# A cond-attention and scan kernel on one core: set-up sums with swapped operands, two PSUM tiles in other banks, and a few prologue steps at other slots

## The diff under test

The `_dcoef` sums are made in two stages: for each weight, four multiplies with the squared styles (32 columns) stationary and 512 columns of squared weights moving write four partial sums to four quarters of the partitions of ps0 or ps1; ScalarE copies these to SBUF; four multiplies with the copy stationary and a constant `fold` matrix (32 columns) moving add the quarters and turn the result. The column sums of w_x are first reduced over the chunks by VectorE. The waits of PE, ACT and POOL for the end of the set-up are gone, x's first tile is loaded ahead of the five weights, and its layer norm stands in VectorE's set-up. `c0`, `c1` and `proj` are in ps2, ps3 and ps2, and `pv` is in ps0. In the prologue, v's copy on ScalarE moves from slot 7 to slot 8 (behind slot 8's convolution start and tanh), and the transposes of p2 and p3 from slot 11 to slot 9.

```diff
--- before.py
+++ after.py
@@ -30,10 +30,10 @@
 BANKS = {
     "pa": [("q", L_ATT), ("xr0", L_INN), ("v", L_ATT), ("g1", L_SCAN), ("out", L_OUT)],
     "pi": [("k", L_ATT), ("xr1", L_INN), ("g0", L_SCAN), ("u", L_ATT), ("w", L_ATT)],
-    "ps0": [("s0", L_ATT), ("vT", L_ATT), ("p0", L_ATT), ("c0", L_INN), ("proj", L_INN)],
-    "ps1": [("s1", L_ATT), ("p1", L_ATT), ("c1", L_INN), ("xnT", L_LN)],
-    "ps2": [("x1oT", L_SCAN), ("s2", L_ATT), ("coefT", L_COEF), ("z0", L_OUT), ("p2", L_ATT), ("pv", L_ATT)],
-    "ps3": [("x1T", L_INN), ("s3", L_ATT), ("z1", L_OUT), ("p3", L_ATT)],
+    "ps0": [("s0", L_ATT), ("vT", L_ATT), ("p0", L_ATT), ("pv", L_ATT)],
+    "ps1": [("s1", L_ATT), ("p1", L_ATT), ("xnT", L_LN)],
+    "ps2": [("x1oT", L_SCAN), ("s2", L_ATT), ("coefT", L_COEF), ("z0", L_OUT), ("p2", L_ATT), ("c0", L_INN), ("proj", L_INN)],
+    "ps3": [("x1T", L_INN), ("s3", L_ATT), ("z1", L_OUT), ("p3", L_ATT), ("c1", L_INN)],
 }
 BANK = {name: bank for bank, held in BANKS.items() for name, _ in held}
 SOFTMAX = (2, 3, 0, 1)
@@ -41,6 +41,11 @@
 
 def active(i, lag):
     return 0 <= i - lag < NB
+
+
+def early(i):
+
+    return i < L_SCAN
 
 
 def held_before():
@@ -152,13 +157,16 @@
             return ap.rearrange("p (m t) -> p m t", m=n)
 
 
-        squares = [ring[:, 2 * i:2 * i + 2, :].rearrange("p r c -> p (r c)") for i in range(2)]
+        squares = [ring[:, 2 * i:2 * i + 2, :].rearrange("p r c -> p (r c)") for i in range(3)]
         cond_sq = gate[:, 0:2 * HM * NB]
         cond_t = z_t[:].rearrange("p m t -> p (m t)")[:, 0:2 * HM * NB].rearrange("p (k b) -> p k b", b=NB)
         ones = xb[0][:, 0:P]
         w_xdt, w_dt = xb[1][0:DS, :], xb[2][0:DS, 0:DS]
         wg, wb = zb[:, 0:CM * 48], xc[:].rearrange("p m t -> p (m t)")[:, 0:CM * 48]
         dco = xn_tok[:, 0:5 * P]
+        parts = [prob[:, i].rearrange("p m t -> p (m t)") for i in range(2)]
+        wg_sum, wb_sum = xr[:, 0, 8:56], xr[:, 1, 8:56]
+        fold = xr[:, 2, 8:40]
 
         s_misc = sem("small_inputs_loaded")
         s_w5 = [sem(f"w5_{i}_loaded") for i in range(5)]
@@ -167,12 +175,14 @@
         s_wout = sem("w_out_loaded")
         s_zero = sem("constants_set")
         s_sq = sem("squares_ready")
+        s_pt = sem("dcoef_parts_in_psum")
+        s_pk = sem("dcoef_parts_kept")
+        s_red = sem("w_x_chunks_summed")
         s_dc = sem("dcoef_sums_in_psum")
         s_dcv = sem("dcoef_sums_kept")
         s_sqrt = sem("sqrt_ready")
         s_a0 = sem("tanh_a_log_ready")
         s_dtw = sem("dt_weights_in_psum")
-        s_wgb = sem("w_x_scaled")
         s_wsum = sem("column_sums_in_psum")
         s_set = sem("setup_step_done")
         s_table = sem("setup_done")
@@ -226,7 +236,7 @@
         s_tg = sem("tanh_gate_ready")
         s_z = sem("z_ready")
         s_out = sem("result_stored")
-        MISC = 8
+        MISC = 9
 
         block = ctx.enter_context(nc.Block())
 
@@ -243,12 +253,12 @@
         @block.sync
         def _(sp):
             for dst, name in ((cond_t, "cond_t"), (cvec[:], "cvec"), (w_x[:], "w_x"), (w_xdt, "w_xdt"), (w_dt, "w_dt"),
-                              (small[:], "small"), (ident[:], "ident"), (mask[:], "mask")):
+                              (small[:], "small"), (fold, "fold"), (ident[:], "ident"), (mask[:], "mask")):
                 sp.dma_start(dst, a[name]).then_inc(s_misc, 16)
+            sp.dma_start(x_tok[:], a["x"][0]).then_inc(s_x, 16)
+            sp.dma_start(s1_res[:], a["cond"][0:1, 0:H].broadcast_to([P, H])).then_inc(s_x, 16)
             for i in range(5):
                 sp.dma_start(w5[:, i], a["w5"][:, i]).then_inc(s_w5[i], 16)
-            sp.dma_start(x_tok[:], a["x"][0]).then_inc(s_x, 16)
-            sp.dma_start(s1_res[:], a["cond"][0:1, 0:H].broadcast_to([P, H])).then_inc(s_x, 16)
             sp.dma_start(w_in[:], a["w_in"]).then_inc(s_win, 16)
             for j, name in enumerate(("ln_g_row", "ln_b_row", "d_row")):
                 sp.dma_start(rows[:, j, :], a[name].broadcast_to([P, CI])).then_inc(s_rows, 16)
@@ -334,15 +344,14 @@
         def _(pool):
             nc.gpsimd.memset(half_n[:], -0.5).then_inc(s_zero, 1)
             nc.gpsimd.memset(half_p[:], 0.5).then_inc(s_zero, 1)
-            pool.wait_ge(s_table, 1)
-            pool.wait_ge(s_rows, 48)
-
             def layer_norm(s, n):
                 if s == 1:
                     pool.wait_ge(s_x, (n + 1) * 32)
                     nc.gpsimd.tensor_tensor(x_tok[:], x_tok[:], s1_res[:], ALU.mult).then_inc(s_xs, 1)
                 if s == 3:
                     pool.wait_ge(s_mv, n + 1)
+                    if n == 0:
+                        pool.wait_ge(s_zero, 3)
                     nc.gpsimd.tensor_scalar(rstd[:, 0:1], mv[:, 1:2], EPS_IN, 1.0, ALU.add, ALU.mult).then_inc(s_ve, 1)
                     pool.wait_ge(s_ve, n + 1)
                     nc.gpsimd.tensor_tensor(rstd[:, 1:2], rstd[:, 0:1], half_n[:], ALU.pow).then_inc(s_rs, 1)
@@ -382,6 +391,8 @@
 
             def scanned(s, j):
                 if s == 15:
+                    if j == 0:
+                        pool.wait_ge(s_rows, 48)
                     pool.wait_ge(s_xnl, 16 * (j + 1))
                     nc.gpsimd.tensor_tensor(zb[:], zb[:], rows[:, 2, :], ALU.mult).then_inc(s_dx, 1)
 
@@ -413,15 +424,20 @@
         def _(act):
             act.wait_ge(s_misc, 16 * MISC)
             nc.scalar.activation(cond_sq, cond_t.rearrange("p k b -> p (k b)"), ACT.Square).then_inc(s_sq, 1)
-            for w in range(5):
-                act.wait_ge(s_w5[w], 16)
-                if w >= 2:
-                    act.wait_ge(s_dc, w - 1)
-                nc.scalar.activation(squares[w % 2], w5[:, w].rearrange("p k o -> p (k o)"), ACT.Square).then_inc(s_sq, 1)
+            for w in range(6):
+                if w < 5:
+                    act.wait_ge(s_w5[w], 16)
+                    if w >= 3:
+                        act.wait_ge(s_pt, w - 2)
+                    nc.scalar.activation(squares[w % 3], w5[:, w].rearrange("p k o -> p (k o)"), ACT.Square).then_inc(s_sq, 1)
+                if w:
+                    act.wait_ge(s_pt, w)
+                    if w >= 3:
+                        act.wait_ge(s_dc, w - 2)
+                    nc.scalar.activation(parts[(w - 1) % 2], bank[f"ps{(w - 1) % 2}"][:], ACT.Copy).then_inc(s_pk, 1)
             act.wait_ge(s_dcv, 5)
             nc.scalar.activation(dco, dco, ACT.Sqrt).then_inc(s_sqrt, 1)
             nc.scalar.activation(a_coef[:], small[:, 1:2], ACT.Tanh).then_inc(s_a0, 1)
-            act.wait_ge(s_table, 1)
 
             def update(step):
                 buf = step % XBUF
@@ -442,7 +458,7 @@
                     kept("xnT", n, flat(xn_t[:]), bank["ps1"][:])
                 if s == 3:
                     kept("k", n, flat(k_t[:]), bank["pi"][:])
-                if s == 7:
+                if s == (8 if early(n + L_ATT) else 7):
                     if n:
                         act.wait_ge(*filled("pv", n - 1))
                     kept("v", n, v_tok[:], bank["pa"][:])
@@ -485,7 +501,7 @@
                     if m:
                         act.wait_ge(s_xst, 64 * m)
                     for hh in range(2):
-                        kept(f"c{hh}", m, xn_tok[:, H * hh:H * hh + H], bank[f"ps{hh}"][:])
+                        kept(f"c{hh}", m, xn_tok[:, H * hh:H * hh + H], bank[BANK[f"c{hh}"]][:])
 
             def coefficients(s, c):
                 if s == 1:
@@ -535,6 +551,16 @@
 
         @block.vector
         def _(dve):
+            def layer_norm(s, n):
+                if s == 3:
+                    dve.wait_ge(s_xs, n + 1)
+                    nc.vector.bn_stats(stat[:], x_tok[:]).then_inc(s_st, 1)
+                    dve.wait_ge(s_st, n + 1)
+                    nc.vector.bn_aggr(mv[:], stat[:]).then_inc(s_mv, 1)
+                if s == 4:
+                    dve.wait_ge(s_rs, n + 1)
+                    nc.vector.tensor_scalar(x_tok[:], x_tok[:], mv[:, 0:1], rstd[:, 1:2], ALU.subtract, ALU.mult).then_inc(s_xn, 1)
+
             count = [0]
 
             def step_done(ins):
@@ -550,16 +576,21 @@
             step_done(nc.vector.tensor_copy(w_x[:, :, 2 * DS:3 * DS], chunks(bank["pi"][:, 96:96 + CM * DS], CM)))
             for dst, col in ((wg, 5), (wb, 6)):
                 step_done(nc.vector.tensor_tensor(chunks(dst, CM), w_x[:], cvec[:, :, col:col + 1].to_broadcast([P, CM, 48]), ALU.mult))
-            nc.vector.memset(mv[:], 0.0).then_inc(s_wgb, 1)
+            for dst, whole in ((wg_sum, wg), (wb_sum, wb)):
+                nc.vector.tensor_reduce(dst, chunks(whole, CM).rearrange("p k c -> p c k"), AX.X, ALU.add).then_inc(s_red, 1)
+            layer_norm(3, 0)
             dve.wait_ge(s_wsum, 1)
             step_done(nc.vector.tensor_scalar(proj[:], bank["pi"][:, 0:48], 1.0 / CI, None, ALU.mult))
             step_done(nc.vector.tensor_tensor(w_x[:], chunks(wg, CM), proj[:, None, :].to_broadcast([P, CM, 48]), ALU.subtract))
```

(84 more changed lines are left out.)

## The computation

```python
def _dcoef(weight, style):
    return rsqrt(einsum('oi,bi->bo', square(weight), square(style)) + EPS_DM)

def L0(x, styles):                    # S = 128 tokens, H = 512, 16 heads of 32
    s1, s2 = styles[:, :H], styles[:, H:]
    x = x * s1[:, None, :]
    x = (x - mean(x)) * rsqrt(var(x) + EPS_IN)
    q_dc, k_dc, v_dc = _dcoef(q_weight, s1), _dcoef(k_weight, s1), _dcoef(v_weight, s1)
    w_dc, u_dc = _dcoef(w_weight, s2), _dcoef(u_weight, s2)
    q, k = heads(x @ Wq.T * q_dc), heads(x @ Wk.T * k_dc)
    v_flat = (x @ Wv.T) * v_dc * s2
    attn = softmax(q @ k.T * scale)
    return (attn @ heads(v_flat)) @ Ww.T * w_dc + v_flat @ Wu.T * u_dc

def L1(x, t_emb):                     # D_INNER = 1024, D_STATE = 16
    xr, gate = split(x @ W_in.T)
    xc = silu(conv(xr + t_emb) + b_conv)
    xn = layernorm(xc) * ln_g + ln_b
    Bm, Cm, dt = split(xn @ W_xproj.T)
    dt = tanh(dt @ W_dt.T + b_dt) * 0.01
    Ad, Bd = 1 - dt * tanh(A_log), Bm * minimum(norm(xn), 1)
    h = clip(h * Ad + Bd * xn, -10, 10)          # one step for each token
    y = Cm . h + D * xn
    return y * silu(gate) @ W_out.T

x = x + L0(x, cond);  x = x + L1(x, cond)
```

## Baseline

| what | value |
| --- | --- |
| time, median of 3 | 2245.18 us (2242.28 to 2249.01) |
| profiled execution: time, span | 2244.72 us, 2242.9 us |
| PE busy | 1960.3 us (87%) |
| DVE busy | 1683.2 us (75%) |
| ACT busy | 1158.1 us (52%) |
| POOL busy | 560.0 us (25%) |
| granted TensorE clock, mean | 0.947 |
| DMA in the first 56 us | 253 GB/s, busy 6 tenths |

### One profiled run, no edit

The page is one execution under the profiler, slowest core; times in us unless marked ns, Lnnn a source line. Parts: engine busy times, 40 slices in busy tenths (PEclk is TensorE's granted clock), DMA queues, the critical chain, the costliest instruction groups (busy, mean ns, idle before and its releaser), DMA issues.

```text
span 2242.9 us, 36862 instructions
## 1 busy us (share of the span) xinstructions
PE 1960.3 (87%) x13872; PEld 1364.0 (61%) x13872; DVE 1683.2 (75%) x2838; ACT 1158.1 (52%) x2411; POOL 560.0 (25%) x486
## 2 busy tenths in 40 slices
PE   8687888889999999999999999999999977676776
PEld 7577777776666666666666666666667642222222
DVE  0355546568889888888888888888888787777674
ACT  2133334336666555555555666566556554555543
POOL 0111121122322333222222222332232222212121
PEclk9998999899999999999999999999999998888888
DMA  6010011137676767677776666676766678999995
GB/s 253 29 34 30 30 56 32 30 80 195 185 197 181 192 179 191 178 190 189 189 186 176 190 174 181 185 199 185 193 179 186 173 200 220 241 242 237 230 237 143
DMA packets 127873, 369.97 MB, mean 165 GB/s; under 512 B 27072, under 2 KB 28096, under 8 KB 126800
## 3 DMA queue, kind: packets, MB, share of 16 engines
q1 hardware_dynamic: 127696, 367.61, 61.6%
HBM read 333.21 MB, written 34.34 MB: 164 GB/s over the span
## 4 chain that ended last, share of the span: by engine, by line
PE 56%; issue 18%; DVE 14%; ACT 8%; POOL 3%; DMA 1%; SPq 0%; POOLq 0%; ACTq 0%; DVEq 0%
PE pi L800 18%; PE pa L800 10%; PE pa L923 8%; PE pa L807 5%; DVE ring L599 5%; PE py L896 4%; PE ps L793 4%; DVE xc L684 4%; PE ps L877 2%; ACT xc L476 2%; ACT prob L457 2%; PE ps L848 2%; PE ps L825 2%; PE pa L781 2%; DVE x_t L653 1%
## 5 line engine op out<-in xcount | busy, mean ns | idle before, releaser
L599 DVE CUSTOM_DVE_ANT_0 ring<-ring,xb,top 128x1024 f32<-128x1024 f32 x512 | 734.4, 1434 | 55.5 <-ACT xb L432 44.5
L432 ACT ACTIVATE xb<-xb,bq 128x1024 f32<-128x1024 f32 x512 | 585.9, 1146 | 316.9 <-DMA xb<-xn_d 273.0
L896 PE MATMUL py<-ring,c_bd 128*32 128x512 f32 x2048 | 278.4, 666 | 125.8 <-DVE ring L599 125.8
L800 PE MATMUL pi<-xn_t,w 128*128 128x128 f32 x2048 | 266.4, 294 | 27.0 <-DVE xn_t L622 24.8
L800 PEld LDWEIGHTS pi<-xn_t,w 128*128 128x128 f32 x2048 | 261.7, 210 | 40.2 <-DVE xn_t L622 27.5
L355 POOL TENSOR_TENSOR prob<-prob,rinv 128x512 f32<-128x512 f32 x128 | 134.2, 1052 | 600.4 <-DVE rinv L646 600.4
L684 DVE SCALAR_TENSOR_TENSOR xc<-xr,cvec,xc 128x128 f32<-128x128 f32 x768 | 261.3, 406 | 0.5 <-ACT xc L476 0.5
L923 PE MATMUL pa<-w_out,z_t 128*128 128x512 f32 x512 | 247.9, 632 | 0.2 <-ACT z_t L436 0.2
L896 PEld LDWEIGHTS py<-ring,c_bd 128*32 128x32 f32 x2048 | 57.6, 115 | 268.7 <-issue 177.3
L457 ACT ACTIVATE prob<-ps,nmax 128x128 f32<-128x128 f32 x512 | 177.7, 356 | 2.3 <-DVE nmax L641 2.3
L923 PEld LDWEIGHTS pa<-w_out,z_t 128*128 128x128 f32 x512 | 99.9, 205 | 125.4 <-issue 125.4
(11 more groups left out here) (126 smaller groups left out, 2955.2 us busy)
## 6 DMA issues: line engine op xcount, KB each, us to landing
xb<-xn_d SPq DMA_DIRECT2D x512, 512.0 KB, 5.5
xn_d<-xn_tok SPq DMA_DIRECT2D x128, 128.0 KB
zb<-xn_d SPq DMA_DIRECT2D x32, 512.0 KB, 5.3
x_tok<-in_x SPq DMA_DIRECT2D x32, 256.0 KB, 2.6
s_res<-in_cond SPq DMA_DIRECT2D x32, 256.0 KB, 4.4
s_res<-in_x_t SPq DMA_DIRECT2D x32, 256.0 KB, 8.1
x_d<-thg SPq DMA_DIRECT2D x128, 64.0 KB
x_o<-x_d SPq DMA_DIRECT2D x32, 256.0 KB, 4.8
```

Source lines behind the costliest of these rows:

```text
L432: nc.scalar.activation(xb[buf][:], xb[buf][:], ACT.Copy, scale=bq[e % 2][:, s:s + 1]).then_inc(s_u, 1)
L599: nc.vector._custom_dve(bass.dve_ops.TENSOR_ADD_SAT, out=ring[:, entry(j, s), :], in0=ring[:, entry(j, s - 1), :], in1=xb[step % XBUF][:], ...
L800: last = nc.tensor.matmul(bank[BANK[name]][:, P * m:P * m + P], weights[:, k, col + P * m:col + P * m + P], src[:, k, :], start=(k == 0), ...
L896: last = nc.tensor.matmul(py[32 * col:32 * col + 32, H * half:H * half + H], c_bd[j % 2][:, s, :], ring[:, entry(j, s), H * half:H * half ...
```

## Forecast, written ahead of the run

It took ScalarE to bound the new set-up, and nearly gapless TensorE work with one stop to bound a full iteration; 2245.2 - 36 (set-up) - 12 (full iterations) - 3 (prologue) = 2194 us, range 2181 to 2207 us.

## Measured

Change in run time: -3.4%.

The changed kernel takes 2166.16 us (median of 4, 2166.02 to 2170.38) against 2243.73 us before (2241.66 to 2249.01): ratio 0.9655, 95% interval 0.9634 to 0.9677, so 77.6 us or 3.4% faster.

The account below looks back on a forecast made before the run.

Parts of the forecast that it names:

- the price of a full iteration: Full iterations: 0.5 to 0.6 us less in each of 22, 12 us together.
- The stop itself: TensorE's 2.26 us wait in a full iteration: with c0 in p2's bank it starts one copy, about 0.6 us, earlier.
- the projection's result (proj): Full iterations: holds the bank of the scan's next transposes, released at 1275.5 us, before the quad ending at 1279.3 us; no new wait.
- The set-up: Start of the kernel: last sum at about 28 us, first q at about 33 us instead of 69.81 us; 36 us less.
- ScalarE becomes the limit: Set-up: squares plus the added copy on ScalarE set the pace, about 2.5 us a weight, an estimate.
- the large multiplies: Set-up: four multiplies with 32 stationary columns per weight, about 0.95 us, half of the scan's 1.92 us for eight.
- the small ones: Set-up: four small multiplies per weight, 1.75 us, a quarter of the old sum's 7.02 us.
- the assumed 11 us: Set-up: the new chain begins at 11 us, as x now lands first.
- The prologue: Nine early iterations: 0.6 us gained from the bank, about 0.3 us lost at u; net 0.3 us each, 3 us.
- the late copy of v: Prologue: v's copy behind the tanh makes u wait for two turns and v's; u starts about 0.3 us later.
- The sum: Whole kernel: 2245.2 - 36 - 12 - 3 = 2194 us.

## Looking back

### Why the prediction was wrong: the steps that held, and the one that was missing

Measured: 77.6 us less, 2166.16 us; forecast: 51 us less, 2194 us.

**The main cause of the outcome** is two things, each shown by a run of its own. The new set-up lets the first item begin 37.4 us earlier in the trace (69.16 to 31.73 us); alone it took 27.5 us off the time. The new list of banks, alone, took 39.1 us off. In the last 19 full iterations that list gave 29.1 us: 11.4 us by a stop of TensorE that is 0.6 us shorter, and 17.7 us by TensorE's clock, which fell to 1.2 GHz behind that stop in 11 of these 19 iterations before and in none after. Most of what the two leave over is from the two moved slots of the prologue, 7.3 us.

**The step that failed is the price of a full iteration.** The prediction multiplied the 0.6 us by which the stop gets shorter by 22 iterations, 12 us, and took the work behind the stop as unchanged; its rows came from an iteration of 59.07 us. Of the last 19 full iterations before, 11 took about 60.67 us, because the work behind the stop (the multiply of probabilities and v, and the first half of the output's) took 6.28 us in place of 4.64 us, at a granted clock of 0.55 in its first 2 us. The change made all 58.47 us, and the full iterations gave 30.8 us. That the idle stop makes the clock fall, and not the banks' order, was shown with the old banks and 16 unused transposes in the stop: 0.36 us of the wait is left, every full iteration from item 13 on takes 59.07 us, and the kernel takes 2225.59 us beside 2242.49 us, 16.9 us less for more work. 11 iterations of 1.6 us are 17.6 us. The Trainium skill, page "TensorE: Matmul & The Clock Gate", section "HAM oscillation", describes such a pattern in another kernel: TensorE waits for a transfer in every turn of a loop, falls back to the half clock and pays for it each time. The traces agree in part: the clock fell at this place in 11 of 19 iterations and not in each, and cost 1.64 us a time.

**The stop itself** was forecast at 0.5 to 0.6 us in each full iteration, since the transposes of the inner block (c0 first) would wait for the first of VectorE's two copies and no longer for both. The stop went from 2.26 us to 1.66 us and the shorter kind of iteration from 59.07 us to 58.47 us: right in mechanism and in size. So was that the projection's result (proj), which now holds the bank of the scan's transposes, costs nothing: it is released at 1268.0 us, and the scan's group of multiplies ahead of those transposes in TensorE's order starts at 1269.83 us.

**The set-up** was forecast at 36 us less and measured at 37.4 us, partly by luck. The last sum ended at 29.2 us (forecast 28) and the first q began at 32.35 us (forecast 33). The forecast that ScalarE becomes the limit, at 2.5 us a weight, did not follow from its own prices: 0.95 us for the large multiplies and 1.75 us for the small ones make 2.7 us for TensorE. It came true (2.49 us) because the small ones took 1.08 us. They had been priced as a quarter of the old sum of 7.02 us, which ran at the slow rate of a launch's start. The new set-up ran at that rate too in two of five profiled executions: there TensorE was the limit at 3.7 us a weight, and the first item began 31.1 us earlier, not 37.4. The squares also began at 13.7 us and not at the assumed 11 us. And 4.4 us of the 37.4 are given back in the first iteration, which waits for the second item's style rows until 43.8 us. With the waits for the end of the set-up put back, the first item began 7.7 us later; the 5.7 us in the time (2171.89 us) are not clear of noise.

**The prologue** was forecast at 3 us less and gave 10.6 us, or 15.0 us from the second item on. Two errors lie in it, of opposite sign. The same half clock was left out: before, PE (TensorE's multiplies) was busy for 0.98 of the 6.30 us ahead of the multiply u, and u, which began at a clock of 0.50, took 6.45 us where the equal multiply w took 3.64 us. With the eight transposes of p2 and p3 in that wait the clock rises earlier, and u takes 3.6 to 5.1 us; with these transposes alone put back the kernel took 2174.34 us, 8.2 us more. And the late copy of v was put at 0.3 us an iteration, but u starts 1.3 us later behind v's multiply (11.2 us, was 9.9); with v's copy alone put back the kernel took 2154.11 us, 12 us less than the changed one. That part of the change works against the rest: it joins PE's waits to 4.6 us, within which the clock had fallen, while waits of 2.65 and 1.80 us with 1.5 us of work between them left it at 2.4 GHz in all but one of the iterations from item 4 to 11.

**The sum**: at the mark of the last item the changed kernel was 78.8 us ahead, for 51 us forecast. The excess of 27.8 us is 18.8 us in the full iterations (30.8 for 12), 7.6 us in the prologue (10.6 for 3) and 1.4 us in the set-up. Behind that mark the profiled execution was 4.5 us longer than before, and the medians lie 4.2 us (after) and 1.0 us (before) below the profiled executions: 78.8 - 4.5 + 4.2 - 1.0 = 77.5, the measured 77.6 us but for rounding.

The parts run alone (27.5 and 39.1 us) lack 11 us of the 77.6. At the last item's mark they lack 9.2 us. Of these, 1.9 us are there at the second item's mark, where the profiled set-ups differ. The other 7.4 us arise from item 2 to 11, where the moved slots, which were in neither run, are worth 7.3 us beside the banks alone (390.9 and 383.6 us).

**What stays open**: why TensorE keeps the slow rate until about 20 us in some launches and until 42.5 us in others of the same set-up; and why the same stop of 2.26 us costs the clock in 11 iterations and not in the other eight.

### What to carry to other kernels

When a change shortens or fills a stop of TensorE, price it with the work behind the stop too: read the granted clock there, and compare the length of many iterations, not of one, since the clock may fall in some of them only (11 of 19 here). Equal groups with unequal lengths (32 instructions in 6.45 us here, in 3.64 us there) are the sign of it in the chain of waits. Work that is needed anyway is the best filling for the longest wait; but a copy moved so that two short waits become one long one can cost more than its own delay: with the early transposes kept and the copy of v left in its old slot, this kernel is 12 us faster than as changed. A row from the first microseconds of a launch is no price for the same work later, nor the other way round.

### What the runs showed of the hardware beyond what I expected

A stop of 2.26 us brought the clock to half in about every second iteration of equal work (11 of 19), one of 1.66 us in none of 19, and one of 0.36 us (6.9 us over 19, with the stop filled) in none; so whether a given stop is punished is not fixed by its length alone. In the set-up the same 32-column multiplies took 1.07 us or 1.87 us for eight instructions, with 1.00 in the profile's clock column for both, because the trace's record of the clock has no entry there: it begins between 19.1 and 20.2 us in three executions, at 42.5 and 42.6 us in two, and at 73.4 us in the kernel before. In the changed kernel the quick kind begins with the record (1.94 us at 15.68 us, 1.07 us at 21.19 us). TensorE was busy for 19.0 of the 20 us from 20 to 40 us in the kernel before, and its small multiplies (32 instructions in 7.02 us, 0.22 us each) were still of the slow kind.
